# Updating and splitting an attention's weights within the last chunk of the stage ahead of it

**Profile.** One profiled execution on the slowest core, in us unless ns is written; L12 is line 12 of the kernel. 1 busy time (PEld: TensorE's weight loads), 2 busy tenths in 40 slices (PEclk: granted clock), 3 DMA queues, 4 the chain that ended last, 5 costly groups with the idle time before them and its releaser, 6 DMA issues. The chain is left out here.

```text
span 2918.0 us, 36494 instructions
## 1 busy us (share of the span) xinstructions
PE 2654.5 (91%) x13043; PEld 1259.6 (43%) x13043; DVE 1587.6 (54%) x2104; ACT 1129.0 (39%) x1832; POOL 955.2 (33%) x544
## 2 busy tenths in 40 slices
PE   7999979999999467999999999999999877999998
PEld 6888855555555122232323233232332223444443
DVE  4788856444474535565556665665556513443343
ACT  2323212222222113666455655566455641222221
POOL 0000000000000014778666785578666770000000
PEclk9999989999999578999999999999999998999999
DMA  4243361011020221212121121122110103000100
GB/s 155 69 138 110 115 234 39 30 41 46 29 80 24 84 71 44 73 44 79 38 73 50 48 72 36 61 73 79 38 59 33 55 1 117 30 30 29 57 29 29
DMA packets 105520, 185.55 MB, mean 64 GB/s; under 512 B 11536, under 2 KB 28048, under 8 KB 104976
## 3 DMA queue, kind: packets, MB, share of 16 engines
q1 hardware_dynamic: 100752, 178.17, 18.6%
q10 hardware_dynamic: 4608, 5.31, 0.6%
HBM read 113.86 MB, written 69.34 MB: 63 GB/s over the span
## 5 line engine op out<-in xcount | busy, mean ns | idle before, releaser
L1739 ACT ACTIVATE att_probs<-att_score_ps,att_exp_scale 128x512 f32<-128x512 f32 x1024 | 644.7, 684 | 487.5 <-PE att_score_ps L1999 475.4
L1837 DVE TENSOR_REDUCE att_row_max<-att_max_ps 128x1 f32<-128x1024 f32 x512 | 608.2, 1218 | 320.6 <-PE att_max_ps L1982 319.4
L1639 POOL TENSOR_TENSOR att_prob_sums<-att_prob_sums,att_probs 128x1024 f32<-128x1024 f32 x256 | 598.8, 2354 | 57.0 <-ACT att_probs L1739 56.4
L1999 PE MATMUL att_score_ps<-att_queries,att_keys 98*128 98x512 f16 x1024 | 329.2, 390 | 56.5 <-ACT att_probs L1739 41.0
L1982 PE MATMUL att_max_ps<-att_keys,att_queries 96*128 96x512 f16 x1024 | 303.4, 386 | 45.3 <-DMA att_keys<-att_key_rows 21.2
L943 POOL TENSOR_TENSOR ffn_var_eps<-ffn_moments,ffn_eps 128x4 f32<-128x4 f32 x16 | 3.2, 199 | 1001.9 <-DVE ffn_moments L1049 1001.9
L2012 PE MATMUL att_mix_ps<-att_probs,att_v 128*32 128x512 f32 x2048 | 275.3, 622 | 2.1 <-DVE att_z L1869 2.0
L1999 PEld LDWEIGHTS att_score_ps<-att_queries,att_keys 98*128 98x128 f16 x1024 | 81.1, 98 | 388.2 <-ACT att_probs L1739 236.0
L1635 POOL TENSOR_TENSOR att_prob_sums<-att_probs 128x1024 f32<-128x1024 f32 x64 | 149.9, 2355 | 260.5 <-ACT att_probs L1739 260.5
L976 ACT ACTIVATE ffn_gated<-ffn_gate_ps,gate_scale 128x512 f32<-128x512 f32 x96 | 66.2, 690 | 381.3 <-PE ffn_up_ps L1133 378.3
L1082 DVE TENSOR_TENSOR ffn_hidden<-ffn_up_ps,ffn_gated 128x512 f32<-128x512 f32 x88 | 60.7, 690 | 258.8 <-ACT ffn_gated L976 258.8
(11 more groups left out here) (220 smaller groups left out, 4576.4 us busy)
## 6 DMA issues: line engine op xcount, KB each, us to landing
att_x_tok<-after_stage SPq DMA_DIRECT2D x16, 1024.0 KB, 9.0
att_queries<-att_query_rows SPq DMA_DIRECT2D x32, 384.0 KB, 4.7
att_keys<-att_key_rows SPq DMA_DIRECT2D x32, 384.0 KB, 6.0
ternary_raw<-in_L_ffn_w SPq DMA_DIRECT2D x3, 2816.0 KB, 15.8
ret_x_t<-in_L_attn_x_T SPq DMA_DIRECT2D x8, 1024.0 KB, 7.3
ret_x_tok<-in_L_attn_x SPq DMA_DIRECT2D x8, 1024.0 KB, 5.4
after_stage<-ret_total SPq DMA_DIRECT2D x8, 1024.0 KB, 4.3
ffn_rows<-after_stage SPq DMA_DIRECT2D x8, 1024.0 KB, 8.0
```

Of the source, the lines that this page charges most:

```text
L1639: nc.gpsimd.tensor_tensor(sums, sums, probs[:, kt % RING, heads], ALU.add).then_inc(pooled, 1)
L1739: nc.scalar.activation(probs[:, kt % RING, PAIR * pair + i], score_ps[:, i], ACT.Exp, scale=exp_scale[:, 0:1]).then_inc(exp_made, 1)
L1837: nc.vector.tensor_reduce(row_max[:, t:t + 1], max_ps[:, t % 2], AX.XY, ALU.max, negate=True).then_inc(maxed, 1)
L1999: nc.tensor.matmul(score_ps[:, i], keys[:, g % 2, j, kt * P:(kt + 1) * P], queries[:, g % 2, j, half * CHUNK:(half + 1) * CHUNK], start=Tr ...
```

**Old kernel.**

| what | value |
| --- | --- |
| median of 3 runs | 2909.39 us (2908.9 to 2911.54) |
| profiled execution, its time / its span | 2919.8 us / 2918.0 us |
| TensorE (PE) busy | 2654.5 us, 91% |
| VectorE (DVE) busy | 1587.6 us, 54% |
| ScalarE (ACT) busy | 1129.0 us, 39% |
| GpSimd (POOL) busy | 955.2 us, 33% |
| granted clock of TensorE, mean | 0.961 of full speed |

**Task.**

```python
x = _layernorm(x + _L0_attn_ref(x, ...))   # retention
x = _layernorm(x + _L0_ffn_ref(x, ...))    # silu(x@gate)*(x@up) @ down, weights rounded to fp8
x = _layernorm(x + _L1_attn_ref(x, ...))   # softmax attention, 16 heads of 32
x = _layernorm(x + _L1_ffn_ref(x, ...))    # the same form with ternary weights

def lora_linear(x, W, b, Bm, Am):          # q, k, v and the output of the attention
    out = jnp.einsum('bld,od->blo', x, W) + b
    upd = jnp.einsum('blr,or->blo', jnp.einsum('bld,rd->blr', x, Bm), Am)   # rank 16
    return out + SCALING * upd
```

**Modification.** The weights' stage is dissolved. Its loads are issued in the last chunk, its matrix products follow hidden tiles 2 to 9 there into the bank pair that a tile does not use, and tiles from 2 on all write the same pair. VectorE's sums, maxima and scales lie in the same tiles; ScalarE makes the high parts after its last tile, and VectorE the low parts in the stage's tail. The first 1024 rows of the attention are loaded in that tail. Buffers that outlive the stage (`kept`, `rows`) are allocated outside, and the ternary weights are loaded in 12 pieces that fill two buffers. The two bias rows are loaded at the start of the attention. `make_lift` holds the former chain of small operations unchanged.

```diff
-        self.raw = sbuf("raw", [P, len(sources), width])
+        self.rest = sbuf("rest", [P, 2 * KT * D * 2 + D])
+        free, self.raw = [0, 0], {}
+        for n, (m, at, end) in enumerate(self.pieces):
+            where = (0, 1, 1 if n in (8, 9) else 0)[m]
+            self.raw[n] = (kept, self.rest)[where][:, free[where]:free[where] + end - at]
+            free[where] += end - at
...
-        for m, source in enumerate(self.sources):
-            eng.dma_start(self.raw[:, m].rearrange("p (t h) -> p t h", t=self.tiles[m]),
-                          source.rearrange("(t p) h -> p t h", p=P)).then_inc(self.loaded[m], 16)
+        for n, (m, at, end) in enumerate(self.pieces):
+            source = self.sources[m]
+            wide = source.shape[1]
+            eng.dma_start(self.raw[n].rearrange("p (t h) -> p t h", h=wide),
+                          source.rearrange("(t p) h -> p t h", p=P)[:, at // wide:end // wide]
+                          ).then_inc(self.loaded[n], 16)
...
+class LoraWeights:
+    FIRST = 2
+    TILES = 8
...
+    def update(self, pe, i, banks):
+        n = i // 2
+        if i % 2 == 0:
+            pe.wait_ge(self.loaded[n], 48)
+        need(pe, self.added, 2 * i)
+        for half, bank in enumerate(banks):
+            k = 2 * (i % 2) + half
+            self.nc.tensor.matmul(bank, self.b_sb[:, n, k * P:(k + 1) * P], self.a_sb[:, n],
+                                  start=True, stop=True).then_inc(self.updated, 1)
...
+    def turn_maxima(self, pe, bank):
+        pe.wait_ge(self.maxed, 9)
+        self.nc.tensor.transpose(bank[0:4, 0:P], self.both[:], self.ident).then_inc(self.max_turned, 1)
+    def spread_top(self, pe, bank):
+        pe.wait_ge(self.top_made, 2)
+        self.nc.tensor.matmul(bank[:, 0:4], self.top_row[:], self.ident[0:4, 0:4], start=True, stop=True
+                              ).then_inc(self.top_spread, 1)
...
+    def high(self, act):
+        act.wait_ge(self.lift_made, 1)
+        for n in range(4):
+            self.nc.scalar.activation(self.w_hi[:, n], self.raw[:, n], ACT.Copy, scale=self.lift[:, n:n + 1]
+                                      ).then_inc(self.hi_made, 1)
...
+    def add(self, dve, i, banks):
+        n = i // 2
+        for half, bank in enumerate(banks):
+            k = 2 * (i % 2) + half
+            dve.wait_ge(self.updated, 2 * i + half + 1)
+            self.nc.vector.scalar_tensor_tensor(out=self.raw[:, n, k], in0=bank, scalar=LORA_SCALE,
+                                                in1=self.raw[:, n, k], op0=ALU.mult, op1=ALU.add
+                                                ).then_inc(self.added, 1)
+        if i % 2 == 1:
+            dve.wait_ge(self.added, 2 * i + 2)
+            self.nc.vector.tensor_reduce(self.largest[:, 0, n:n + 1], self.raw[:, n], AX.XY, ALU.max,
+                                         apply_absolute_value=True).then_inc(self.maxed, 1)
...
+    def join_maxima(self, dve):
+        dve.wait_ge(self.maxed, 8)
+        self.nc.vector.tensor_tensor(self.both[:], self.largest[:, 0], self.largest[:, 1], ALU.max
+                                     ).then_inc(self.maxed, 1)
+    def take_top(self, dve, bank):
+        dve.wait_ge(self.max_turned, 1)
+        self.nc.vector.tensor_reduce(self.top[:], bank[0:4, 0:P], AX.X, ALU.max).then_inc(self.top_made, 1)
+        dve.wait_ge(self.top_made, 1)
+        self.nc.vector.tensor_copy(self.top_row[:], self.top[:].to_broadcast((4, P))).then_inc(self.top_made, 1)
...
+    def low(self, dve, n):
+        flat = "p t h -> p (t h)"
+        dve.wait_ge(self.hi_made, n + 1)
+        self.nc.vector.scalar_tensor_tensor(out=self.w_lo[:, n].rearrange(flat), in0=self.raw[:, n].rearrange(flat),
+                                            scalar=self.lift[:, n:n + 1], in1=self.w_hi[:, n].rearrange(flat),
+                                            op0=ALU.mult, op1=ALU.subtract).then_inc(self.lo_made, 1)
+    def finish(self, dve):
+        dve.wait_ge(self.lo_made, 4)
+        dve.wait_ge(self.chain, 8)
...
+        def tile_slot(final, u, j):
+            if not (final and lora):
+                return slot(u, j)
+            return (slot(u, j) + min(max(j - lora.FIRST, 0), lora.TILES + 1)) % 2
+        def lora_banks(j):
+            s = (tile_slot(True, 1, j) + 1) % 2
+            return gate_ps[:, s], up_ps[:, s]
...
+                    if lora and first and u == 0:
+                        lora.load_biases(sp)
+                    if lora and last and u == 1:
+                        sp.wait_ge(beside.made, HT)
+                        beside.finish(sp)
+                        for n in range(4):
+                            lora.load_b(sp, n)
+                        for n in range(2):
+                            lora.load_raw(sp, n)
+                        sp.wait_ge(residual, c * TT)
+                        for n in range(4):
+                            lora.load_a(sp, n)
+                        for n in range(2, 4):
+                            lora.load_raw(sp, n)
                     if not (first and u == 0):
                         sp.wait_ge(normed, c * TT)
                         sp.dma_start(tokens_of(x_out, c - 1), total[:, 1 - u]).then_inc(stored[1 - u], 16)
             over_pairs(sp, pair)
+            if lora:
+                sp.wait_ge(lora.updated, 2 * lora.TILES)
+                sp.wait_ge(stored0, 16)
+                sp.dma_start(x_tok[:, 0], tokens_of(x_out, 0)).then_inc(next_loaded, 16)
+                sp.wait_ge(residual, CHUNKS * TT)
+                sp.wait_ge(stored1, 16)
+                sp.dma_start(x_tok[:, 1], tokens_of(x_out, 1)).then_inc(next_loaded, 16)
             sp.wait_ge(normed, CHUNKS * TT)
             sp.dma_start(tokens_of(x_out, CHUNKS - 1), total[:, 1]).then_inc(stored1, 16)
+            if lora:
+                sp.wait_ge(next_loaded, 32)
...
-                        nc.scalar.activation(gated[:, (u * HT + j) % 2], gate_ps[:, slot(u, j)],
+                        nc.scalar.activation(gated[:, (u * HT + j) % 2], gate_ps[:, tile_slot(last and u == 1, u, j)],
...
+            if lora:
+                lora.high(act)
...
                         if beside and last and u == 0:
                             beside.quantise(dve, j)
+                        if lora and last and u == 1:
+                            tile = j - lora.FIRST
+                            if j == 0:
+                                lora.bias_maxima(dve)
+                            if 0 <= tile < lora.TILES:
+                                lora.add(dve, tile, lora_banks(j))
+                            if tile == lora.TILES - 1:
+                                lora.join_maxima(dve)
+                            if tile == lora.TILES:
+                                lora.take_top(dve, lora_banks(j)[0])
+                            if tile == lora.TILES + 1:
+                                lora.make_lift(dve, lora_banks(j - 1)[1])
...
             for step in range(7):
                 finish(PAIRS - 1, CHUNKS - 1, 1, step)
+                if lora and step in (4, 5):
+                    lora.low(dve, step - 4)
+            if lora:
+                lora.low(dve, 2)
+                lora.low(dve, 3)
+                lora.finish(dve)
...
-            def project(c, u, j):
+            def project(c, u, j, final):
                 n = c * HT + j
+                beyond = 1 if final and lora and j > lora.FIRST else 0
...
-                        pe.wait_ge(taken, n - 1)
+                        pe.wait_ge(taken, n - 1 + beyond)
                     for k in range(KT):
                         for part in (x_hi, x_lo):
-                            last = nc.tensor.matmul(bank[:, slot(u, j)], weight[:, k, j * P:(j + 1) * P],
+                            last = nc.tensor.matmul(bank[:, tile_slot(final, u, j)], weight[:, k, j * P:(j + 1) * P],
                                                     part[:, u, k], start=(k == 0 and part is x_hi),
...
                     for j in range(HT):
-                        project(c, u, j)
+                        final = last and u == 1
+                        project(c, u, j, final)
                         if j >= LAG:
                             down(c, j - LAG)
+                        if lora and final:
+                            tile = j - lora.FIRST
+                            if tile == 0:
+                                pe.wait_ge(gate_made, c * HT + j)
+                                pe.wait_ge(hidden_made, c * HT + j)
+                            if 0 <= tile < lora.TILES:
+                                lora.update(pe, tile, lora_banks(j))
+                            if tile == lora.TILES:
+                                lora.turn_maxima(pe, lora_banks(j)[0])
+                            if tile == lora.TILES + 1:
+                                lora.spread_top(pe, lora_banks(j - 1)[1])
...
             for u in range(HALVES):
                 sp.sem_inc(stored[u], 16)
```

(131 more changed lines are left out.)

156 lines of the change are left out of this document (15 added, 141 removed).

**Outcome.** Faster: a run takes 0.89% less time than it did.

The changed kernel took 2887.21 us, the median of four runs (2881.99 to 2888.23); the kernel before took 2909.76 us beside it. The ratio is 0.9911, with a 95% interval of 0.9895 to 0.9928. Two repeats on another chip gave 2886.03 us against 2913.96 us (0.9903, 0.9887 to 0.9918) and 2881.87 us against 2911.59 us (0.9900, 0.9883 to 0.9917). The change is faster by 22.5, 27.9 and 29.7 us, where 40 us were forecast.

The account below looks back on a forecast made before the run. TensorE was taken to bound the first feed-forward stage's last chunk, a serial chain the gap to the attention. 966 + 11.2 + 3.2 + 4.8 = 985 against 1025.15 saves 40 us: 2869.5 us, between 2863 and 2879 us.

Parts of the forecast that it names:

- The direction: Whole kernel: faster by over 0.2% at chance 0.96, within 0.2% at 0.02, slower by over 0.2% at 0.02.
- taking the whole gain of the stretch off the median: Attention's first transpose moves from 1025.15 to 985, so 40 us saved, giving a forecast time of 2869.5 us.
- The updates in the full chunk: First feed-forward stage's last chunk: TensorE's 16 updates, 27.67 us at clock 0.52, estimated at 14 us at 1.00.
- 2 us for loads: Last chunk, at the first update: up to 2 us for the loads, so the last product ends near 966.
- The low parts ahead of the normalisation: Stage's tail: two of four low parts, 2.3 us each, less 1.4 us that VectorE idled, add 3.2 us.
- 11.2 us tail: From the last down product's end to the last store's issue: 961.13 - 949.96 = 11.2 us in the kernel before.
- From the last store to the first transpose: Last store's issue to the next stage's first transfer: 4.8 us, after which the attention starts at 985.
- The two low parts said to run beside the store: Stage's end: the other two of VectorE's four low parts, 2.3 us each, run beside the store.
- the transpose, which was to come at once: Attention's start: it starts at 985 and transposes at once, against 1025.15 before.
- The fear that the single bank pair would stall the projections: Last chunk: nine projections each stalled some 5 us, 45 us lost, time 2914 us; slower by over 0.2% had chance 0.02.
- The later bias rows: Loading the bias rows later should cost nothing.
- the loads in twelve pieces: Loading the ternary weights in twelve pieces should cost nothing.

**Why the prediction was wrong, point by point.**

**The main cause of the gain is the closed gap.** The weights' stage and the loading of rows left the serial stretch between two stages. From the issue of chunk 5's store in the first feed-forward stage to the attention's first transpose it fell from 170.5 us to 133.35 us. In four traces of the kernel before and its variants with the weights' stage in place it took 170.5 to 171.0 us; in five of the kernel after and its variants with all work in the chunk it took 133.34 to 133.35 us. With only the loading of the rows put back it took 138.81 us, so of the 18.65 us that TensorE had waited ahead of the transposes this loading is worth 5.5 us. With the rank-16 updates left out it took 118.03 us. The direction and this mechanism were right.

**The step that failed: taking the whole gain of the stretch off the median, with the rest of the kernel put at no change.** The prediction took 40 us off 2909.5 us and had no term for the stages ahead of the stretch and behind it. The stretch gave 37.1 us, and the timed runs fell by only 22.5 us, in two repeats by 27.9 and 29.7 us. The table sets the traces side by side (stretch: store of chunk 5 to first transpose; behind: first transpose to the issue of the last store):

| kernel | execution | stretch | behind |
| --- | --- | --- | --- |
| before | 2919.8 us | 170.5 us | 1888.2 us |
| before, repeated | 2914.2 us | 171.0 us | 1882.8 us |
| before, unused buffers ahead | 2910.7 us | 170.5 us | 1880.5 us |
| after | 2887.06 us | 133.35 us | 1890.9 us |
| after, repeated | 2882.69 us | 133.35 us | 1884.8 us |
| after, repeated once more | 2878.64 us | 133.35 us | 1881.6 us |

An execution's time less the part behind is 1030.2 to 1031.6 us in the kernel before and 996.2 to 997.8 us in the kernel after: up to the first transpose the change is worth 32.3 to 35.5 us whichever two are compared, 34.0 us between the means. That is 37.3 us from the stretch, less 1.9 us in the chunks ahead of it (below) and less 1.4 us up to the first store, where the traces scatter too much to call it a cost (522.2 to 523.6 us before, 523.4 to 525.2 us after).

The part behind, whose work the change leaves as it is but for two bias rows, varies by 7.6 us over the three traces of the kernel before and by 9.3 us over those of the kernel after. Taking the means above off the medians puts it at an estimated 1879 to 1883 us in typical runs of the kernel before and at 1885 to 1890 us in typical runs of the kernel after. So 4 to 12 of the 34 us were missing from the medians, the largest part of the error. With the loading of the rows put back, or the updates left out, the part behind took 1877 us in one trace each, so the changed stages don't force the long side.

The variation goes with TensorE's clock. Over the 57 timed runs of the kernel before that stand beside the experiments, the three with a mean clock of 0.959 took 2919.1 us in the mean, and the eleven with 0.964 took 2909.3 us; which of the two follows from the other that doesn't show. The step of the attention's first 32 maxima took 67.04 us at 0.73 and 62.44 us at 0.80 in two executions of the kernel after. The page "TensorE: Matmul & The Clock Gate" of the Trainium skill (section "HAM oscillation — how this bites in real kernels") describes a loop in which the clock falls at each wait for a transfer, so that the next products start slow. The traces agree in that the clock is low where TensorE waits: over the 20 us between the two stages, in which it was busy for 0.28 us, the mean clock was 0.55, and in the attention's first step, with its loads, 0.87. Idle products that held the clock up in these steps saved 4.9 us in the kernel before and 6.4 us in the kernel after. So they don't show why the changed kernel's executions fall more often on the long side; that cause stays open.

**A term that was not in the sum: the chunks ahead.** From the first to the sixth store of the first feed-forward stage 331.0 us became 332.9 us in every trace of the changed kernel, 0.38 us for each chunk, though the work is the same. The down products take 432 ns instead of 428 ns. Shifting the buffers of the kernel before by the 88 bytes of the change's four small ones left them at 429 ns, and putting those four into one buffer of 128 bytes in the kernel after left them at 433 ns; the cause is open.

**Terms that were mis-sized.** The stretch was forecast at 170.5 - 40 = 130.5 us; three terms make up the 2.9 us.

- The updates in the full chunk were to add 14 us, and 2 us for loads. The last down product ended 112.7 us after the store of chunk 5 instead of 95.3 us: 17.4 us. The loads were in time, as TensorE was busy without a break from 890 to 950. Each of the eight tiles grew by 2.0 us, from 5.34 us without the updates to 7.34 us, 16.0 us together, so a tile's pair costs 2.0 us and not 27.67 x 0.52 / 8 = 1.8 us. Most of the other 1.4 us is, by estimate, some 0.04 us more for every tile of the stretch (5.34 us where the kernel before took 5.30) and the small products that turn and spread the maxima.
- The low parts ahead of the normalisation were to add 3.2 us to the 11.2 us tail. It took 15.2 us, 4.0 us more: GpSimd's two small operations on the way to the normalisation, 0.20 and 1.01 us before, took 2.21 and 2.99 us beside VectorE's low parts, so VectorE still waited 0.90 us for them when its two low parts were done.
- From the last store to the first transpose 4.8 us were forecast and 5.5 us came. The two low parts said to run beside the store outlast it by some 0.3 us and end the stage at 988.74. The attention's first operation stands at 989.24, and the transpose, which was to come at once, at 989.72.

**What held.** The fear that the single bank pair would stall the projections was unfounded: TensorE was busy for all 20.00 us between 920 and 940 at a clock of 1.00, and without the updates a tile took 5.34 us with the same bank pair, with one wait of 0.87 us in the chunk. The later bias rows showed no stall: the attention took 37.1 us from its first transpose to the loading of its first queries, 37.4 us before. That the loads in twelve pieces cost nothing is not shown, since the chunks in which they lie are the slower ones above.

**What to carry to other kernels.**

A gap between two stages is worth closing with work that fits beside a bound engine, and its price is what the bound engine pays for it, here 2.0 us for the products of each tile. A gain read in one stretch is not yet the gain of the median: compare the profiled execution's own time with the timed median first. Here they lay 10 us apart; the stretch was the same to within 0.5 us in every trace of the same kernel, and the variation came from stages whose work the change left alone. Where a stage starts with waits for transfers, a few idle products on TensorE may be worth more than they cost: here 60 in such a wait and 32 behind it saved 4.9 and 6.4 us.

**What the runs showed of the hardware that was not expected.**

- A GpSimd operation on 128x4 elements took 2.21 us instead of 0.20 us, and the one behind it, a power, 2.99 us instead of 1.01 us, while VectorE ran operations with two SBUF operands of 128x2048 elements, 2.3 us each. The Trainium skill's "SBUF — State Buffer" (section "SBUF: two separate sides") says that of such a pair the one that starts first holds the port that both share for its whole instruction, and the other waits. The trace agrees, since the first one ended as the first low part did (976.99 + 2.21 = 979.20; 976.82 + 4.58 / 2 = 979.11).
- More work on TensorE can make a kernel faster: with 60 idle products in a wait and one behind each of 32 maxima, the time fell from 2913.96 to 2909.04 us and from 2886.03 to 2879.61 us. In the step of the maxima the mean clock was 0.96 and 0.92 with them, and 0.73 to 0.80 without. The step itself isn't always shorter: 62.01 us with them in the kernel after, and 62.44 us in its fastest execution without.
- The same down products took 428 ns in the kernel before and 432 ns in the kernel after (means over five chunks, within 1 ns in every trace looked at), with the clock at 1.00 in both; why is not known.
